# Part of the context's normalisation and the residual rows' scaling on ScalarE, with the context taken ahead of the x rows

## The diff under test

ScalarE, not VectorE, normalises the third of the three context parts of each batch and scales the residual rows. It computes `scale * x + bias`, so GpSimd makes the bias, `-mean * rstd`, for each: `c_shift` and `h_shift`. New semaphores carry this. TensorE and ScalarE turn and copy the context before the x rows of the same step.

```diff
 SyncE, load_ctx(b), and before the first late weights
                 sp.wait_ge(ctx_norm, b + 1 - SLOTS)
+                sp.wait_ge(last_norm, b + 1 - SLOTS)
 GpSimd, step(i)
                 if t is not None:            # t = ends(i - 3)
                     pool.wait_ge(resid_stats, t + 1)
+                    if t >= 2:
+                        pool.wait_ge(h_made, t - 1)
...
                     pool.tensor_tensor(rrs[s][:, 1:2], rrs[s][:, 0:1], mhalf[:, 0:1], ALU.pow).then_inc(resid_rstd, 1)
+                    pool.wait_ge(resid_rstd, t + 1)
+                    pool.tensor_scalar(h_shift[s][:, :], rmv[s][:, 0:1], rrs[s][:, 1:2], -1.0, ALU.mult,
+                                       ALU.mult).then_inc(h_shift_made, 1)
...
                     pool.tensor_tensor(rs[s][:, 1, :], rs[s][:, 0, :], mhalf[:, :], ALU.pow).then_inc(ctx_rstd, 1)
+                    pool.wait_ge(ctx_rstd, b + 1)
+                    if b >= 2:
+                        pool.wait_ge(last_norm, b - 1)
+                    pool.tensor_scalar(c_shift[s][:, :], mv[s][:, 2, 0:1], rs[s][:, 1, 2:3], -1.0, ALU.mult,
+                                       ALU.mult).then_inc(c_shift_made, 1)
                     x = starts(b)
                     if x is not None:
-                        pool.wait_ge(ctx_rstd, b + 1)
 ScalarE, step(i)
-                t = starts(i)                # the copy of z1_ps, now behind those of zt_ps0, zt_ps1
...
+                t = starts(i)
...
+                b = batch(i + 1)             # ahead of the exponential of batch(i - 1)
+                if b is not None:
+                    s, s4 = b % 2, b % SLOTS
+                    act.wait_ge(c_shift_made, b + 1)
+                    if b >= SLOTS:
+                        act.wait_ge(mix_made, b + 1 - SLOTS)
+                    act.activation(z[s4][:, 2, 0:D2], c_sb[s4][:, 2, :], ACT.Identity, bias=c_shift[s][:, 0:1],
+                                   scale=rs[s][:, 1, 2:3]).then_inc(last_norm, 1)
...
+                t = ends(i - 4)              # behind the copies of q_ps
+                if t is not None:
+                    s, s4 = t % 2, t % SLOTS
+                    act.wait_ge(h_shift_made, t + 1)
+                    if t >= SLOTS:           # waits for h_out, scattered, h_transposed of t - SLOTS
...
+                    act.activation(h_sb[s4][:, 0:D1], resid[s4][:, :], ACT.Identity, bias=h_shift[s][:, 0:1],
+                                   scale=rrs[s][:, 1:2]).then_inc(h_made, 1)
 VectorE, step(i)
-                    for k in range(3):
+                    for k in range(2):
                         ins = dve.tensor_scalar(z[s4][:, k, 0:D2], c_sb[s4][:, k, :], mv[s][:, k, 0:1],
                                                 rs[s][:, 1, k:k + 1], ALU.subtract, ALU.mult)
...
+                    if new >= 2:             # ahead of bn_aggr into mv
+                        dve.wait_ge(last_norm, new - 1)
...
-                if routed is not None:
-                    dve.tensor_scalar(h_sb[r4][:, 0:D1], resid[r4][:, :], rmv[r2][:, 0:1], rrs[r2][:, 1:2], ALU.subtract,
-                                      ALU.mult).then_inc(h_made, 1)
 TensorE, turn_ctx(b) and step(i)
                 pe.wait_ge(ctx_norm, b + 1)
+                pe.wait_ge(last_norm, b + 1)
...
+                if i > 0 and batch(i) is not None:
+                    turn_ctx(i)
                 if i > 0 and starts(i) is not None:
                     turn_x(starts(i))
-                if i > 0 and batch(i) is not None:
-                    turn_ctx(i)
```

More of the change, by code:

```diff
@@ L209, in program @@
         x_dev = sb("x_dev", [P, 8])
+        c_shift, h_shift = two("c_shift", [P, 1]), two("h_shift", [P, 1])
         x_part, logit_part = two("x_part", [P, NE]), two("logit_part", [P, NE])
@@ L251, in program @@
             "query_weights_in", "value_weights_in", "cols_in", "small_in", "made", "shared_in", "expert_in")
-        router_in, router_ready, fold_t_made, fold_t_ready, router_made, x_dev_made, x_part_made, parts_read = sems(
-            "router_in", "router_ready", "fold_t_made", "fold_t_ready", "router_made", "x_dev_made", "x_part_made", "parts_read")
+        router_in, router_ready, fold_t_made, fold_t_ready, router_made, x_dev_made, x_part_made, parts_read, c_shift_made, h_shift_made, last_norm = sems(
+            "router_in", "router_ready", "fold_t_made", "fold_t_ready", "router_made", "x_dev_made", "x_part_made", "parts_read", "c_shift_made",
+            "h_shift_made", "last_norm")
         x_in = sems(*[f"x_in{s}" for s in range(8)])
@@ L401, in late_weights @@
                     sp.wait_ge(ctx_norm, B)
+                    sp.wait_ge(last_norm, B)
                     alone(sp)
@@ L603, in step @@
             def step(i):
-                t = starts(i)
[L605 to L609, removed]
                 b = batch(i)
@@ L617, in step @@
                     act.activation(zt1[s], zt_ps1[0:D2C, 0:LK], ACT.Copy).then_inc(ctx_t_copied, 1)
+                t = starts(i)
+                if t is not None:
+                    act.wait_ge(x_transposed, t + 1)
+                    if t >= 2:
+                        act.wait_ge(q_made, t - 1)
+                    act.activation(z1t[t % 2], z1_ps, ACT.Copy).then_inc(x_t_copied, 1)
                 b = batch(i - 2)
@@ L658, in step @@
                                    scale=qs1[:, 0:1]).then_inc(q_copied, 1)
+                t = ends(i - 4)
+                if t is not None:
+                    s, s4 = t % 2, t % SLOTS
+                    act.wait_ge(h_shift_made, t + 1)
+                    if t >= SLOTS:
+                        o = t - SLOTS
+                        act.wait_ge(h_out[s4], (o // SLOTS + 1) * 16)
+                        act.wait_ge(scattered[s4], (o // SLOTS + 1) * 16 * TOP)
+                        act.wait_ge(h_transposed, o + 1)
+                    alone(act)
+                    act.activation(h_sb[s4][:, 0:D1], resid[s4][:, :], ACT.Identity, bias=h_shift[s][:, 0:1],
+                                   scale=rrs[s][:, 1:2]).then_inc(h_made, 1)
                 t = ends(i - 5)
```

## What the kernel has to compute

```python
x = x + cross_attention(layernorm(x), ctx)     # x 32 x 100 x 256, ctx 32 x 361 x 192, E = 256
# in cross_attention both inputs are normalised again, with gains and offsets;
# q, k, v, softmax(q k^T / 16) v, then Wo and bo
h = layernorm(x)
shared = gelu(h @ ws1 + bs1) @ ws2 + bs2
gates = top 3 of softmax(h @ Wr + br), 31 experts
routed = sum over experts of gate * (gelu(h @ We1 + Be1) @ We2 + Be2)
out = x + shared + routed
```

## Where the time went without the edit

| | before |
|---|---|
| time, median of 3 runs | 494.42 us (491.37 to 495.31) |
| profiled execution, its time | 493.22 us |
| profiled execution, its span | 491.6 us |
| PE / PEld / DVE / ACT / POOL busy | 93% / 81% / 72% / 51% / 66% of the span |
| same, 60 to 90 us, busy in 30 us | 27.92 / 22.20 / 27.85 / 18.88 / 22.86 us |
| chain that ended last, by engine | PE 43%, POOL 21%, issue 12%, DVE 7%, DMA 7% |
| granted TensorE clock, mean | 0.99 |

### One profiled run, no edit

The page is one execution under the profiler, slowest core; times in us unless marked ns, Lnnn a source line. Parts: engine busy times, 40 slices in busy tenths (PEclk is TensorE's granted clock), DMA queues, the critical chain, the costliest instruction groups (busy, mean ns, idle before and its releaser), DMA issues.

```text
span 491.6 us, 13630 instructions
## 1 busy us (share of the span) xinstructions
PE 457.9 (93%) x3168; PEld 398.5 (81%) x3168; DVE 354.0 (72%) x1614; ACT 248.6 (51%) x823; POOL 324.2 (66%) x382
## 2 busy tenths in 40 slices
PE   8899999999898989879999999999999999999991
PEld 8687777776776867658999899999999999999891
DVE  4969889898989897773676567766666666661784
ACT  1455757565666657463455444545545555553220
POOL 3324777778787868672588788878878888884000
PEclk9999999999999999999999999999999999999997
DMA  7565768777577944893599899988888888876998
GB/s 240 150 199 167 243 226 264 228 251 243 187 242 266 309 163 149 292 331 112 127 185 181 173 186 187 171 140 143 134 139 136 135 138 136 141 103 110 350 349 312
DMA packets 81152, 97.55 MB, mean 198 GB/s; under 512 B 9201, under 2 KB 65906, under 8 KB 81074
## 3 DMA queue, kind: packets, MB, share of 16 engines
q1 hardware_dynamic: 60786, 70.79, 47.6%
q0 software_dynamic: 19248, 25.40, 30.5%
q10 hardware_dynamic: 1040, 0.48, 0.5%
HBM read 54.91 MB, written 41.73 MB: 197 GB/s over the span
## 4 chain that ended last, share of the span: by engine, by line
PE 43%; POOL 21%; issue 12%; DVE 7%; DMA 7%; SPq 4%; ACT 1%; POOLq 1%; DVEq 0%; ACTq 0%
PE bank L1247 15%; PE bank L1258 15%; POOL expert_rows_in L552 12%; DMA sum<-y_sb,token 4%; PE bank L1236 4%; POOL rs L530 3%; POOL rrs L523 2%; DMA w_all<-sum 2%; PE bank L1163 1%; SPq L464 1%; POOL sum L574 1%; SPq L463 1%; SPq L465 1%; DMA xt<-expert_rows_in 1%; PE bank L1154 1%
## 5 line engine op out<-in xcount | busy, mean ns | idle before, releaser
L574 POOL DMA_INDIRECT sum<-y_sb,token x105 | 169.1, 1611 | 48.4 <-issue 25.5
L674 ACT ACTIVATE up<-bank,b_all 128x128 f32<-128x128 f32 x260 | 81.1, 363 | 100.8 <-PE bank L1247 64.7
L1247 PE MATMUL bank<-xtt,w1b 128*128 128x128 f32 x840 | 111.3, 275 | 0.3 <-ACT xtt L700 0.3
L1258 PE MATMUL bank<-w_all,up 128*128 x420 | 108.5, 381 | 0.0
L1247 PEld LDWEIGHTS bank<-xtt,w1b 128*128 128x128 f32 x840 | 102.1, 192 | 0.8 <-ACT xtt L700 0.5
L968 DVE TENSOR_SCALAR y_sb<-bank,gate,inverse 128x256 f32<-128x256 f32 x105 | 57.1, 544 | 55.5 <-PE bank L1258 55.1
L552 POOL DMA_INDIRECT expert_rows_in<-xt,slot x75 | 74.9, 998 | 25.7 <-issue 25.4
L1258 PEld LDWEIGHTS bank<-w_all,up 128*128 128x128 f32 x420 | 71.8, 191 | 5.7
L960 DVE COPY w1b<-w_all 128x512 f32 x105 | 48.6, 463 | 16.6 <-PE bank L1247 5.5
L700 ACT ACTIVATE xtt<-bank 128x256 f32<-128x256 f32 x105 | 40.1, 383 | 40.1 <-PE bank L1236 39.1
L1236 PE MATMUL bank<-ident,xt 128*128 128x128 f32 x210 | 40.0, 273 | 1.0 <-DMA xt<-expert_rows_in 1.0
(11 more groups left out here) (198 smaller groups left out, 905.5 us busy)
## 6 DMA issues: line engine op xcount, KB each, us to landing
xt<-expert_rows_in SPq DMA_DIRECT2D x105, 132.0 KB
w_all<-in_w SPq DMA_DIRECT2D x47, 256.0 KB, 5.1
w_all<-in_ctx SPq DMA_DIRECT2D x32, 288.0 KB, 3.0
w_all<-sum SPq DMA_DIRECT2D x15, 384.0 KB, 6.8
sum<-pad_rows SPq DMA_DIRECT2D x1, 3328.0 KB
w_all<-in_x SPq DMA_DIRECT2D x25, 128.0 KB, 3.2
sum<-y_sb SPq DMA_DIRECT2D x25, 128.0 KB, 4.1
sum<-xt SPq DMA_DIRECT2D x25, 128.0 KB, 4.3
```

Of the source, the lines that this page charges most:

```text
L574: pool.indirect_dma_start(sums[s], bass.IndirectOffsetOnAxis(ap=token[sx][:, 0:1], axis=0), y_sb[sx][:, :], None, compute_op=ALU.add).then ...
L674: ins = act.activation(up[s][:, m * P:m * P + P], up_ps[s][:, m * P:m * P + P], ACT.Gelu, bias=b1_all[:, e, m:m + 1].rearrange("p o n -> p ...
L1247: mm = pe.matmul(up_ps[s][:, m * P:m * P + P], w[:, c * INTER + m * P:c * INTER + m * P + P], xtt[s][:, c * P:c * P + P], start=(c == 0), ...
L1258: mm = pe.matmul(down_ps[s], up[s][:, m * P:m * P + P], w, start=(m == 0), stop=(m == 1))
```

## Timing with the edit

Change in run time: +0.53%.

| | before | after |
|---|---|---|
| time, median of 14 runs each | 493.02 us (491.37 to 496.9) | 496.72 us (494.15 to 499.37) |
| ratio | | 1.0053, 95% interval 1.003 to 1.0075 |
| profiled execution, time / span | 493.22 / 491.6 us | 496.92 / 495.3 us |
| VectorE / ScalarE / GpSimd busy, us | 354.0 / 248.6 / 324.2 | 339.7 / 270.9 / 344.7 |
| granted TensorE clock, mean | 0.99 | 0.989 |

The change made the kernel slower by 0.53%, 2.6 us. VectorE lost 14.3 us of work, ScalarE gained 22.3 us and GpSimd 20.5 us.

A forecast was written before the change was run, and what follows sets the result against it. The prediction took GpSimd to bound the attention stage: 8.7 us more work in 120, less usable wait for VectorE, meant 2.6 to 9 us of loss over 210 us. It expected +4 us, 498.5 us, range 487 to 506 us.

The forecast's parts named there:

- GpSimd is nearly full and the chain runs through it: Attention stage, 60 to 180 us: waits run mostly through GpSimd, which idles only 7.2 of 120 us for VectorE's means.
- Each shift priced like x_dev: GpSimd, 60 to 180 us: 20 + 17 shifts at 0.27 us, 10.0 us, or 8.7 us net of x_dev's wait.
- If GpSimd can use its whole wait for VectorE: Attention stage: 7.2 us of wait absorbs shifts, leaving 2.6 us loss over 210 us; with half usable, 9 us.
- VectorE's relief comes mostly off waits: VectorE, attention stage: some 12 us in 120 removed, mostly from waits, as GpSimd's power comes no earlier; no gain summed.
- The sum: Whole kernel: GpSimd's added shifts less the wait they can use up, expected +4 us, 498.5 us.
- The context ahead of the x rows helps TensorE: TensorE, attention stage: the new order helps an engine where the chain doesn't lie; no size given.
- The strongest way to the other side: Attention stage: means 0.3 us earlier in 32 steps, GpSimd's additions in idle time: -10 us, 484.5 us; over 1% faster 0.22.

## Afterwards

### Why the prediction had the side right and the sizes wrong

The main cause of the outcome: GpSimd was already the full engine of the attention stage, and the change gave it two more small instructions, `c_shift` for every batch and `h_shift` for every tile, so that ScalarE could take work from VectorE. With these two instructions left out of the changed kernel it ran in 488.06 us, 0.9909 of the kernel before (0.9882 to 0.9936); with them it runs at 1.0053 (1.003 to 1.0075). They cost some 7 us, the rest of the change gains 4.5 us, and 2.6 us of loss remain. In the traces the two instructions move the start of the last batch's power, near the end of the attention stage, from 185.1 to 191.8 us; before the change it was 188.6 us.

- **GpSimd is nearly full and the chain runs through it.** Right. The kernel before with nothing but the two instructions added, their results unused, took 505.7 us, 1.0272 (1.0235 to 1.0309). Part of that may be a lower TensorE clock (0.968 to 0.980 on average in five of its six executions, 0.982 to 0.994 in the kernel before), but in the sixth, at 0.989, the stage alone was 9.4 us longer. Before the change GpSimd idled only 7.2 of the 120 us from 60 to 180 us for VectorE's means.
- **Each shift priced like x_dev, the product of two columns, at 0.27 us with the idle before it.** Too small. c_shift took 0.36 us with the idle before it (5.0 + 1.9 us for 19 of them), h_shift 0.41 us (4.9 + 1.6 us for 16). At those figures 20 + 17 of them are 14.2 us in the stretch and not 10.0. The instructions around them grew too: between the first and the last batch power GpSimd's other instructions took 123.3 us in sum, and 118.2 us with the two left out. A shift multiplies two columns and an immediate, by another operation than x_dev's. The nearest row was not near enough.
- **If GpSimd can use its whole wait for VectorE, 2.6 us of loss, and if only half, 9 us.** In the stretch that was read nearly all was used: 7.2 us fell to 1.0 us in 60 to 180 us, and to 2.3 us with the two instructions alone and no relief. But the stretch doesn't stand for the stage: over all 32 batches GpSimd waited 32.7 us for VectorE before the change, 23.7 us of it before 60 us, where the pipeline fills, and 19.9 us after. Scaling the 7.2 us up to 210 us would give 12.6.
- **"VectorE's relief comes mostly off waits", so it entered the sum with nothing of its own.** This is the step that failed by most. Without the two instructions the rest of the change, which is this relief with ScalarE's share and the new order, made the kernel 0.9% faster, 4.5 us. With the two instructions in place the relief was worth 6.2 us of the stage in the traces (last batch power at 198.0 us without it and 191.8 us with it), and up to 10.8 us by the ratios 1.0272 and 1.0053, which may hold some of the clock's part. The new order, which is in all these figures, made no measurable change alone (0.9986, 0.9959 to 1.0013). The prediction had the power that VectorE waits for come no earlier; with the relief alone the last batch's power came 3.5 us earlier. Little of this came off GpSimd's waits for VectorE, 32.7 us before and 31.9 us with the relief alone. Most came off GpSimd's own instructions, which got shorter with the same work: 118.2 us and not 120.8 us in sum, the one-column power 0.568 and not 0.630 us. That accounts for 2.6 of the 3.4 us by which the stage shrank. Why they get shorter no run isolates.
- **The sum, +4 us to 498.5 us.** Measured were +2.6 us by the ratio and a median of 496.72 us. The side and the range held, but that the figure came near is in part luck, as two errors cancel: the shifts alone cost 9.4 us of the stage in the trace and 13.4 us by the ratio, more than was summed, and the relief was worth far more than the nothing that it was given.
- **The context ahead of the x rows helps TensorE, where the chain doesn't lie.** Right. With the order changed alone TensorE's wait ahead of the x rows' transposes fell from 5.8 to 0.2 us in the stage, and the kernel's time didn't change measurably (0.9986).
- **The strongest way to the other side, -10 us**, had the two engines pace each other and the shifts fall into idle time. That GpSimd's wait can take some of the shifts holds: it fell by 12.8 us in the stage, where the shifts took 20.2 us. The rest didn't fit, and the gain was put too large as well: even with the shifts left out altogether it was 0.9%, 4.5 us.

ScalarE wasn't the cause. After the change it waited 15.7 us for c_shift in 60 to 180 us, just ahead of the exponential, which looks like a new stall. With the normalisation moved behind the exponential the kernel took 497.68 us, 1.0098 (1.0067 to 1.0128), no quicker; ScalarE then waited for VectorE's maximum instead. Before the change it had waited 27.7 us for that maximum over the stage. Nor did ScalarE's new work hold TensorE up: ahead of the attention product TensorE waited 13.5 us for ScalarE's copies in the kernel with the two GpSimd instructions added and nothing new on ScalarE, and 4.1 us with all of ScalarE's new work and the two instructions left out. Whether the version with the moved normalisation is really slower than the change itself, and why, stays open: the intervals overlap.

Each part by itself was close to neutral: the context's part alone 1.001 (0.9986 to 1.0034), the residual's part alone 1.002 (0.9997 to 1.0042). The last batch's power started at 188.9 and 191.4 us. That the two together cost more than the sum of these two, 1.003, isn't shown; the intervals allow both.

### What to carry to other kernels

Before work is moved from a busy engine to a free one, count what the move makes a third engine do, and look at that engine's occupancy, idle and issue time included, ahead of its share of busy time. Don't put the relief of an engine off the chain at nothing because it has waits: here it was worth 0.9% with the rest of the change, and in the stage's trace mostly because the instructions of the engine on the chain became shorter. Add up the waits over the whole stage, the filling of the pipeline included, and measure the move once without its helper instructions. A helper instruction on one column is cheap in elements and not in time: price it by what its own kind takes, with the idle before it.

### What the runs showed of the hardware

GpSimd's one-column instructions differ by operation: 0.19 us for the product of two columns alone, 0.265 us for c_shift (a product with an immediate besides; shortest of 32: 0.264 us), 0.58 us for a one-column power and 1.01 us for a power of four columns. The same one-column power took 0.96 us in one place, at 103.21 us of the changed kernel:

```profile
103.21 0.96 POOL L529 TENSOR_TENSOR rrs<-rrs,mhalf 128x1 f32<-128x1 f32 x1
104.27 0.26 POOL L531 TENSOR_SCALAR h_shift<-rmv,rrs 128x1 f32<-128x1 f32 x1
```

VectorE in that time:

```profile
103.03 0.40 DVE L828 TENSOR_SCALAR w_all<-w_all,mv,rs 128x256 f32<-128x256 f32 x1
103.34 0.24 DVE L832 TENSOR_TENSOR picks<-iota_e,xt 128x93 f32<-128x93 f32 x1
103.51 0.24 DVE L837 TENSOR_TENSOR slotp<-picks,slotf 128x93 f32<-128x93 f32 x1
```

At 116.87 us, where VectorE was waiting for this power, it took 0.58 us. The Trainium skill says in "SBUF — State Buffer", section "Who interferes with whom", that VectorE and GpSimd share one pair of ports: a VectorE instruction in a two-port mode, which a `tensor_scalar` can enter, has the pair for the whole instruction if it issues first, and one with two inputs in SBUF contends with GpSimd's reads. The rows fit that, with a `tensor_scalar` and then a comparison and a product of two SBUF tensors running; whether the `tensor_scalar` was in such a mode isn't seen, and no run here isolates the cause. The one-column power's mean in the stage was 0.630 us before, 0.568 us in the changed kernel without the shifts, and 0.667 us with them. So work taken off VectorE went with shorter instructions on GpSimd, and more instructions on GpSimd with longer ones.

ScalarE's price was regular: 0.55 us for 192 columns and 0.60 us for 256, with bias and scale read from columns, where VectorE took 0.37 and 0.39 us (mean of one; three of the first kind in a row took 0.31 us each). The Trainium skill, "ScalarE: Activation LUTs", section "What ACT_TABLE_LOAD costs", gives 186 ns, 93 ns more for each such column operand, and 0.833 ns an element: as an estimate 0.53 and 0.59 us, and the trace agrees within 0.02 us.
